# The root of the gates on ScalarE and VectorE in place of GpSimd, and gate rows ahead of the next weights

## The chip, the cores and the metric

One core of a Trainium2 chip runs the whole program. The time is that of the device in microseconds, from launch to end; the profile's span runs from the first to the last instruction. Five engines work side by side and wait for each other by semaphores: TensorE (PE, its weight loads PEld), VectorE (DVE), ScalarE (ACT), GpSimd (POOL), and SyncE (SP), which issues nearly all transfers. TensorE's clock has two levels, 2.4 and 1.2 GHz; the profile gives the granted part of full speed.

## The reference, cut to what matters

The program is a stack of four blocks of cross attention and feed-forward over 1024 tokens of width 256. The change lies in the last feed-forward, a mixture of 32 experts of which each token uses 8:

```python
scores = jax.nn.sigmoid(logits)                      # tokens x 32
sb = scores + gate_bias
...                                                  # two of four groups, then the best 8
wsel = jnp.take_along_axis(scores, topi, axis=1)
wsel = wsel / wsel.sum(-1, keepdims=True) * ROUTED_SCALE      # 2.5
cw = jnp.zeros((T, E), jnp.float32).at[jnp.arange(T)[:, None], topi].add(wsel)
x_lat = x @ fc1_w.T
h = relu2(jnp.einsum('tl,eil->eti', x_lat, w1))      # relu2: the square of the relu
h = h * cw.T[:, :, None]
y_lat = jnp.einsum('eti,eli->tl', h, w2)
routed = y_lat @ fc2_w.T
shared = relu2(x @ shared_up_w.T) @ shared_down_w.T
return (shared + routed).reshape(orig_shape)
```

## The kernel before, in words

The order of the work is written by hand, engine by engine, with a wait ahead of each instruction that needs one. In the last feed-forward it goes like this.

**Routing.** ScalarE takes exp(-logits) into `lb` (128 tokens to a partition, 8 tiles x 32 experts = 256 columns). VectorE adds 1, takes the reciprocal (L1888, `sig`), adds the bias, and picks the experts with a row of small operations up to a mask `rep` (L1926). As the hidden values are squared after the gate is multiplied in, the gate itself enters by its square root. VectorE forms `lc` = `lb` x (sum of the chosen scores) / 2.5, the inverse of each gate (L1928 to L1930), and releases `lread`; GpSimd raises it to the power -1/2 (L568) and releases `root`; VectorE multiplies by the mask (L1932) and releases `gates`. TensorE then transposes the gates (L1056), ScalarE copies them out of PSUM, and SP stores them to DRAM (L388), from where a row of one expert can be spread over all partitions.

**Shared expert.** In the meantime TensorE works on the shared expert in eight chunks: products up, ScalarE's relu (L1398) and square (L1402), products down. It runs two chunks up ahead. The transposes of the gates stand in its order behind the fifth product down, ScalarE's copy of them behind the sixth square.

**Routed experts.** 32 experts, each for two halves of 512 tokens, make 64 units, eight to a group. Of each unit TensorE does three products up (`up_7`) and three down (`down_7`), as values are split in a high and a low part. VectorE's L1953 takes the relu and multiplies by the gates' root (`mid_t`), ScalarE squares it twice (L1420, L1421), VectorE makes the remainder (L1942). Gates of an expert lie in one of four buffers (two in `early`, two in `late`), filled by `gates_in_7` (L385, 512 KB); a buffer is free when the expert four places before it has been gated by L1953.

**Weights.** A chunk j holds the weights of two experts (256 KB), in one of two places of `wring` (L380). ScalarE makes the high parts (L1107) and GpSimd the remainders (`remainders_7`, L575). `weights_7(j)` may issue only when GpSimd has made the remainders of chunk j - 2. GpSimd's remainders of the first two chunks stand in its order behind the power.

**SP's order in the loop** is what the second half of the change touches:

```python
for j in range(2, E3 // 2):
    if j + 1 < E3 // 2:
        weights_7(j + 1)
    gates_in_7(2 * j)
    gates_in_7(2 * j + 1)
```

Everything on SP is issued in this order, so a transfer of gates can stand behind the wait of the weights ahead of it.

Of the kernel before, what the change touches and what calls it, by code (L numbers as in the profile page):

```python
# [23 lines left out]
ALU = mybir.AluOpType  # L24
ACT = mybir.ActivationFunctionType
# [3 lines left out]
P = 128  # L29
B, S, D = 16, 64, 256  # L30
TOK = B * S
NT = TOK // P
# [14 lines left out]
E3, LAT3, SH3, G3 = 32, 128, 512, 4  # L47
TOP3, TOPG3, SCALE3 = 8, 2, 2.5
# [63 lines left out]
class Chain:  # L112
# [9 lines left out]
    def link(self, ins):  # L122
        ins.then_inc(self.sem, 1)
        self.n += 1
        self.eng.wait_ge(self.sem, self.value())
# [11 lines left out]
def flamingo_kernel(nc, x_in, ctx_in, ctxT_in, rows_in, early_in, late_in, w1_in, w2_in, w3_in,  # L137
                    mask1_in, mask2_in, identb_in, sel0_in, sel1_in, sel3_in, out):
    with ExitStack() as stack:
        def sb(name, shape, dt=F32):  # L140
            return stack.enter_context(nc.sbuf_tensor(name, shape, dt))
# [44 lines left out]
        mhalf = sb("mhalf", [P, 32])  # L186
# [10 lines left out]

        SCR = 18 * NT * E3
        lg, la, lb, lc, ld, top8 = (kpair[:, SCR + n * NT * E3:SCR + (n + 1) * NT * E3] for n in range(6))
        gsc = sb("gsc", [P, NT * G3])  # L200
        gsd = sb("gsd", [P, NT * G3])
        rk, rk2 = (kpair[:, at:at + NT * G3 * G3] for at in (SCR + 6 * NT * E3, SCR + 6 * NT * E3 + NT * G3 * G3))
        red = sb("red", [P, NT])
# [78 lines left out]
        def cw_rows(c):  # L282

            out_, at = [], c * P
            while at < (c + 1) * P:
                e = min(at // I1, E1)
                end = (c + 1) * P if e == E1 else min((e + 1) * I1, (c + 1) * P)
                out_.append((at - c * P, end - at, e))
                at = end
            return out_  # L290
# [37 lines left out]
        @block.sync  # L328
        def _(sp):

            first = sum(ECOL["wk0"])
            sp.dma_start(early[:, 0:first], early_in[:, 0:first]).then_inc(s_first, 16)
            sp.dma_start(ctxT[:, :, 0:HALF], ctxT_in[:, :, 0:HALF]).then_inc(s_first, 16)
            sp.dma_start(ctxT[:, :, HALF:TOK], ctxT_in[:, :, HALF:TOK]).then_inc(s_early, 16)
            sp.dma_start(early[:, first:EN], early_in[:, first:EN]).then_inc(s_early, 16)
            sp.dma_start(rows[:, :], rows_in.partition_broadcast(P)).then_inc(s_rows, 16)
            sp.dma_start(late[:, :], late_in).then_inc(s_late, 16)
            for dst, src in ((identb[:, :], identb_in), (sel0[:, :], sel0_in), (sel1[:, :], sel1_in),
                             (m8[:, :, :], mask1_in), (mraw[:, :], mask2_in),
                             (ctx[:, :, :], ctx_in)):  # L340
                sp.dma_start(dst, src).then_inc(s_misc, 16)

            f3, f5, f7 = Fs[3], Fs[5], Fs[7]

            def gates_in(n):
                half = n // C1
                for r, rows_, e in cw_rows(n % C1):
                    sp.dma_start(CW[r:r + rows_, n % 4, :],
                                 gates_dram[e:e + 1, half * HALF:(half + 1) * HALF].partition_broadcast(rows_)
                                 ).then_inc(cw_land[n % 4], 16)  # L350

            for n in range(FF[3]):
                if n >= 2:
                    sp.wait_ge(f3["up_lo"], n - 1)
                    sp.wait_ge(f3["down_lo"], n - 1)
                sp.dma_start(wring[:, n % 2, 0:W1COLS], w1_in[n % C1]).then_inc(f3[f"land{n % 2}"], 16)
                if n == 2:
                    sp.wait_ge(f3["gT_ready"], 1)
                    sp.dma_start(gates_dram, gF).then_inc(s_stored, 16)
                    sp.wait_ge(s_stored, stored_base + 16)  # L360
                    for m in range(4):
                        gates_in(m)
                elif n >= 4:
                    sp.wait_ge(f3["mid"], n - 3)
                    gates_in(n)
            for n in range(FF[5]):
                if n < 2:
                    sp.wait_ge(f3["up_lo"], FF[3] - 1 + n)
                    sp.wait_ge(f3["down_lo"], FF[3] - 1 + n)
                else:  # L370
                    sp.wait_ge(f5["up_lo"], n - 1)
                sp.dma_start(wring[:, n % 2, 0:W2COLS], w2_in[n % C2]).then_inc(f5[f"land{n % 2}"], 16)
            sp.wait_ge(f5["up_lo"], FF[5])
            for c in range(2):
                sp.dma_start(wring[:, c, 0:2 * W3COLS], w3_in[c]).then_inc(f7[f"land{c}"], 16)

            def weights_7(j):
                sp.wait_ge(f5["up_lo"], FF[5] + j - 1)
                sp.wait_ge(f5["down_lo"], FF[5] + j - 1)
                sp.dma_start(wring[:, j % 2, 0:2 * W3COLS], w3_in[j]).then_inc(f7[f"land{j % 2}"], 16)  # L380

            def gates_in_7(e):
                if e >= 4:
                    sp.wait_ge(f7["act"], 2 * (e - 4) + 2)
                sp.dma_start(CW7[e % 4], gates7_dram[e:e + 1, :].partition_broadcast(P)).then_inc(cw_land[e % 4], 16)  # L385

            sp.wait_ge(f7["gT_ready"], 1)
            sp.dma_start(gates7_dram, gF7).then_inc(s_stored, 16)  # L388
            sp.wait_ge(s_stored, stored_base + 32)
            for e in range(4):  # L390
                gates_in_7(e)
            weights_7(2)
            for j in range(2, E3 // 2):
                if j + 1 < E3 // 2:
                    weights_7(j + 1)
                gates_in_7(2 * j)
                gates_in_7(2 * j + 1)
            for t in range(NT):
                sp.wait_ge(Fs[8]["resid"], NT + t + 1)
                sp.dma_start(out[:, t, :], x[:, t, :]).then_inc(s_out, 16)  # L400
            sp.wait_ge(s_out, 16 * NT)
# [3 lines left out]
        def _(pool):  # L405
# [105 lines left out]
            for stage in range(3):  # L511
                n = (1 << stage) * D
                u = src.rearrange("p (a two n) -> p a two n", two=2, n=n)
                v = dst.rearrange("p (a two n) -> p a two n", two=2, n=n)
# [49 lines left out]
            ln(7)  # L564

            f5, f7 = Fs[5], Fs[7]
            pool.wait_ge(f7["lread"], 1)
            pool.tensor_tensor(lc[:, :], lc[:, :], mhalf[:, 0:1].to_broadcast([P, NT * E3]), ALU.pow).then_inc(f7["root"], 1)  # L568
            pool.wait_ge(A[6]["pv_full"], NT)

            def remainders_7(c, at):
# [533 lines left out]
        def _(act):  # L1105
            def copy(o, i):
                return nc.scalar.activation(o, i, ACT.Copy)  # L1107
# [59 lines left out]
            for s in range(NT + 2):  # L1167
                t = s
                if t < NT:
                    for h in range(2):  # L1170
                        act.wait_ge(a["sc_free"], 2 * t + h + 1)
                        v = probs[:, t % 2, h * HALF:(h + 1) * HALF]
# [56 lines left out]
            f = Fs[1]  # L1229
# [25 lines left out]
            f = Fs[3]  # L1255
# [124 lines left out]
            f = Fs[7]  # L1380
# [13 lines left out]
            for n in range(FF[8]):  # L1394
                act.wait_ge(f8["up"], n + 1)
                if n >= 2:
                    act.wait_ge(f8["h"], n - 1)
                nc.scalar.activation(sbuf_s[:, n % 2, :], ps[:, 4 + n % 2, :], ACT.Relu).then_inc(f8["act"], 1)  # L1398
                act.wait_ge(f8["act"], n + 1)
                if n >= 2:  # L1400
                    act.wait_ge(f8["down"], n - 1)
                nc.scalar.activation(sbuf_h[:, n % 2, :], sbuf_s[:, n % 2, :], ACT.Square).then_inc(f8["h"], 1)  # L1402
                if n == 5:
                    act.wait_ge(f["gT_full"], 1)
                    copy(gF7.rearrange("p (a n) -> p a n", a=2), ps[0:E3, 6:8, :]).then_inc(f["gT_ready"], 1)
# [31 lines left out]
        def _(v):  # L1437
            ch = Chain(v, s_dve)
            link = ch.link
# [144 lines left out]
            def view(buf, e):  # L1584
                return buf[:, 0:NT * e].rearrange("p (t e) -> p t e", t=NT)

            def over(small, e):
                return small.unsqueeze(2).to_broadcast([P, NT, e])
# [52 lines left out]
            f = Fs[1]  # L1641
# [240 lines left out]
                    ln_norm(7, t - 1)  # L1882

            f7, f8 = Fs[7], Fs[8]
            sig, sbv, mk, rep = la, lg, lc, ld
            v.wait_ge(f7["e"], 1)
            link(v.tensor_scalar(lb[:, :], lb[:, :], 1.0, 1e37, ALU.add, ALU.min))
            link(v.reciprocal(sig[:, :], lb[:, :]))  # L1888
# [37 lines left out]
            link(v.tensor_tensor(rep[:, :], rep[:, :], mk[:, :], ALU.not_equal))  # L1926
            link(v.tensor_tensor(mk[:, :], sig[:, :], rep[:, :], ALU.mult))
            link(v.tensor_reduce(red[:, :], view(mk, E3), AX.X, ALU.add))  # L1928
            link(v.tensor_scalar(red[:, :], red[:, :], 1.0 / SCALE3, None, ALU.mult))
            v.tensor_tensor(view(mk, E3), view(lb, E3), over(red[:, :], E3), ALU.mult).then_inc(f7["lread"], 1)  # L1930
            v.wait_ge(f7["root"], 1)
            v.tensor_tensor(rep[:, :], rep[:, :], mk[:, :], ALU.mult).then_inc(f7["gates"], 1)  # L1932

            def shared_residual(t):

# [128 lines left out]
```

## Time and profile before

| What | Value |
|---|---|
| median of 3 runs | 911.57 us (910.29 to 913.41) |
| the profiled execution's own time | 912.13 us |
| its span | 909.9 us |
| busy share of the span: PE, PEld, DVE, ACT, POOL | 83%, 64%, 63%, 45%, 39% |
| mean granted clock of TensorE | 0.874 |
| chain that ended last, by engine | PE 43%, DVE 25%, POOL 11%, ACT 8%, issue 8%, DMA 4% |

A busy share is a mean over four blocks with different limits; the chain names, from the end backwards, what each step waited for. "issue" in it is time in which an engine waited for nothing that the profile shows.

### The profile page before, as it was taken

How to read it: one execution, taken by the hardware profiler on the slowest of the kernel's cores; microseconds unless marked ns; L12 is line 12 of the kernel's file. 1: busy time of each engine (PE TensorE's matmuls, PEld its weight loads, DVE VectorE, ACT ScalarE, POOL GpSimd, SP SyncE). 2: the span in 40 equal slices, each digit the busy share in tenths (PEclk: the TensorE clock that was granted, in tenths of full speed). 3: DMA queues.
4: the chain of work that ended last, by engine and by line, in shares of the span. 5: the costliest groups of instructions: out<-in, count | busy, mean ns of one | idle time of the engine just before them, and what ended most of it. 6: DMA issues, size and time to landing. Idle time of an engine off the chain costs nothing.

```text
span 909.9 us, 14736 instructions
## 1 busy us (share of the span) xinstructions
PE 753.9 (83%) x5352; PEld 584.5 (64%) x5352; DVE 574.3 (63%) x1169; ACT 411.0 (45%) x784; POOL 355.4 (39%) x400
## 2 busy tenths in 40 slices
PE   5888769498889999989999988498838994199997
PEld 4666635366668888778777667287727963077775
DVE  4769432751788886866778647635883460078886
ACT  2443111225345657545554535244355331058885
POOL 5101420342885554724445513434210109912331
PEclk9969669659999999989999979699955588599999
DMA  9500000001435454423333100011000000056663
GB/s 365 183 1 1 1 0 1 1 0 34 139 124 165 149 171 145 145 87 116 117 116 111 47 24 24 24 38 32 1 0 4 4 1 0 5 166 227 220 213 122
DMA packets 29053, 75.65 MB, mean 83 GB/s; under 512 B 3877, under 2 KB 5053, under 8 KB 28477
## 3 DMA queue, kind: packets, MB, share of 16 engines
q1 hardware_dynamic: 28844, 73.74, 24.8%
q0 software_dynamic: 144, 1.05, 0.3%
q8 instruction: 41, 0.67, 0.3%
q14 instruction: 24, 0.19, 0.1%
HBM read 73.49 MB, written 1.28 MB: 82 GB/s over the span
## 4 chain that ended last, share of the span: by engine, by line
PE 43%; DVE 25%; POOL 11%; ACT 8%; issue 8%; DMA 4%; DVEq 0%; SPq 0%; POOLq 0%; ACTq 0%
PE ps L589 39%; POOL kpair L568 5%; DMA early<-gates_rows 3%; DVE mid_t L1953 2%; DVE xn L1447 2%; DVE x L1525 2%; ACT probs_r L1107 2%; POOL ctx L474 2%; DVE st L1528 2%; DVE hid_h L1748 1%; DVE hid_h_r L1629 1%; POOL probs_r L451 1%; DVE mid_t L1742 1%; DVE vpair L1496 1%; DVE early L1802 1%
## 5 line engine op out<-in xcount | busy, mean ns | idle before, releaser
L589 PE MATMUL ps<-qT_r,probs_r 128*128 128x512 f32 x768 | 231.3, 405 | 7.8 <-POOL probs_r L451 5.0
L589 PEld LDWEIGHTS ps<-qT_r,probs_r 128*128 128x128 f32 x768 | 144.2, 192 | 42.1 <-POOL probs_r L451 7.4
L451 POOL TENSOR_TENSOR probs_r<-wring,probs_r 128x512 fp32r<-128x512 f32 x72 | 99.6, 1383 | 45.3 <-ACT probs_r L1107 44.1
L589 PE MATMUL ps<-probs_r 128*128 128x512 f32 x288 | 106.2, 410 | 11.2 <-DVE hid_h_r L1629 10.6
L1107 ACT ACTIVATE probs_r<-wring 128x256 fp32r<-128x256 f32 (+1 forms) x160 | 80.2, 504 | 49.3 <-PE ps L589 41.8
L429 POOL TENSOR_SCALAR ve<-mv 128x1 f32<-128x1 f32 x64 | 15.9, 248 | 202.2 <-DVE mv L1529 198.1
L589 PE MATMUL ps<-xn_r,probs_r 128*128 128x512 f32 x288 | 91.5, 400 | 0.0
L1629 DVE TENSOR_TENSOR hid_h_r<-hid_h,probs_r 128x512 fp32r<-128x512 f32 x72 | 58.4, 811 | 41.8 <-ACT probs_r L1107 41.5
L458 POOL TENSOR_TENSOR probs_r<-wring,probs_r 128x256 fp32r<-128x256 f32 x56 | 48.4, 864 | 84.0 <-ACT probs_r L1107 83.3
L589 PEld LDWEIGHTS ps<-probs_r 128*128 128x128 f32 x288 | 55.5, 193 | 29.5 <-DVE hid_h_r L1629 17.5
L1206 ACT ACTIVATE act_s<-ps 128x512 f32<-128x512 f32 x72 | 43.1, 598 | 60.2 <-PE ps L589 59.6
L1742 DVE TENSOR_TENSOR mid_t<-kpair,ps 128x512 f32<-128x512 f32 x56 | 38.0, 679 | 42.1 <-PE ps L589 22.5
L589 PEld LDWEIGHTS ps<-xn_r,probs_r 128*128 128x128 f32 x288 | 55.8, 194 | 12.9
L589 PE MATMUL ps<-kpair_r,probs_r 128*128 128x512 f32 x192 | 56.2, 401 | 7.4 <-DVE kpair_r L1942 5.9
L1107 ACT ACTIVATE probs_r<-hid_h 128x512 fp32r<-128x512 f32 x72 | 45.0, 626 | 34.3 <-DVE hid_h L1748 31.8
L575 POOL TENSOR_TENSOR probs_r<-wring,probs_r 128x256 fp32r<-128x256 f32 x32 | 29.5, 921 | 75.7 <-ACT probs_r L1107 75.4
L589 PE MATMUL ps<-hid_h_r,probs_r 128*128 128x512 f32 x144 | 58.0, 403 | 0.0
L1420 ACT ACTIVATE kpair_r<-mid_t 128x512 fp32r<-128x512 f32 x64 | 40.2, 628 | 19.8 <-DVE mid_t L1953 18.3
L568 POOL TENSOR_TENSOR kpair<-kpair,mhalf 128x256 f32<-128x256 f32 x1 | 41.1, 41140 | 20.4 <-DVE kpair L1930 20.4
L1748 DVE TENSOR_TENSOR hid_h<-mid_t,act_s 128x512 f32<-128x512 f32 x56 | 42.5, 759 | 8.5 <-ACT act_s L1206 6.7
L589 PEld LDWEIGHTS ps<-kpair_r,probs_r 128*128 128x128 f32 x192 | 34.1, 188 | 21.2 <-DVE kpair_r L1942 12.4
L1942 DVE TENSOR_TENSOR kpair_r<-kpair,kpair_r 128x512 fp32r<-128x512 f32 x64 | 44.5, 696 | 3.8 <-ACT kpair L1421 1.4
(260 smaller groups left out, 1429.5 us busy)
## 6 DMA issues: line engine op xcount, KB each, us to landing
wring<-w_dram SPq DMA_DIRECT2D x56, 384.0 KB, 3.1
wring<-w_dram SPq DMA_DIRECT2D x32, 256.0 KB, 2.6
early<-gates_rows SPq DMA_DIRECT2D x16, 512.0 KB, 4.6
late<-gates_rows SPq DMA_DIRECT2D x16, 512.0 KB, 5.4
kpair<-gates_rows SPq DMA_DIRECT2D x28, 256.0 KB, 3.4
late<-late_dram SPq DMA_DIRECT2D x1, 5243.0 KB, 25.6
kpair<-gates_rows SPq DMA_DIRECT2D x8, 224.0 KB, 3.4
kpair<-gates_rows SPq DMA_DIRECT2D x8, 192.0 KB, 3.3
```

Source lines behind the costliest of these rows:

```text
L451: pool.tensor_tensor(WL[:, n % 2, 0:W2COLS], wring[:, n % 2, 0:W2COLS], WH[:, n % 2, 0:W2COLS], ALU.subtract).then_inc(Fs[l]["up_lo"], 1)
L458: pool.tensor_tensor(WL[:, n % 2, W2COLS:W1COLS], down_weights(l, n), WH[:, n % 2, W2COLS:W1COLS], ALU.subtract).then_inc(Fs[l]["down_lo"], 1)
L568: pool.tensor_tensor(lc[:, :], lc[:, :], mhalf[:, 0:1].to_broadcast([P, NT * E3]), ALU.pow).then_inc(f7["root"], 1)
L575: pool.tensor_tensor(W7[1][:, c, w], wring[:, c, w], W7[0][:, c, w], ALU.subtract).then_inc(f5[part + "_lo"], 1)
L589: return pe.matmul(o, lhsT, rhs, start=start, stop=stop, skip_group_check=True)
L1107: return nc.scalar.activation(o, i, ACT.Copy)
L1206: nc.scalar.activation(sbuf_s[:, n % 2, :], ps[:, bank, :], ACT.Silu).then_inc(f["act"], 1)
L1420: nc.scalar.activation(HH7[:, k % 4, :], sbuf_t[:, k % 2, :], ACT.Square).then_inc(Fs[5]["h_hi"], 1)
L1629: v.tensor_tensor(HL[:, n % 2, :], sbuf_h[:, n % 2, :], HH[:, n % 2, :], ALU.subtract).then_inc(Fs[l]["h_lo"], 1)
L1742: v.tensor_tensor(sbuf_t[:, n % 2, :], CW[:, n % 4, :], ps[:, 5 + 2 * (n % 2), :], ALU.mult).then_inc(f3["mid"], 1)
L1748: v.tensor_tensor(sbuf_h[:, n % 2, :], sbuf_t[:, n % 2, :], sbuf_s[:, n % 2, :], ALU.mult).then_inc(f3["h"], 1)
L1942: v.tensor_tensor(H7[1][:, k % 4, :], H7[0][:, k % 4, :], HH7[:, k % 4, :], ALU.subtract).then_inc(Fs[5]["h_lo"], 1)
```

## The change

The inverse of the gates is not formed any more. VectorE takes the reciprocal of the sum, multiplies it by 2.5, and then the scores by that, which gives the gates in `sig`. ScalarE takes their square root into `lb`, behind its fourth square of the shared expert. VectorE improves it by one Newton step, (gate / root + root) / 2, and multiplies by the mask. GpSimd's power is gone. On SP the rows of expert 2j are issued ahead of the weights j + 1, the rows of expert 2j + 1 behind them as before.

```diff
+        sig = la
...
             for j in range(2, E3 // 2):
+                gates_in_7(2 * j)
                 if j + 1 < E3 // 2:
                     weights_7(j + 1)
-                gates_in_7(2 * j)
                 gates_in_7(2 * j + 1)
...
-            pool.wait_ge(f7["lread"], 1)
-            pool.tensor_tensor(lc[:, :], lc[:, :], mhalf[:, 0:1].to_broadcast([P, NT * E3]), ALU.pow).then_inc(f7["root"], 1)
...
                 nc.scalar.activation(sbuf_h[:, n % 2, :], sbuf_s[:, n % 2, :], ACT.Square).then_inc(f8["h"], 1)
+                if n == 3:
+                    act.wait_ge(f["lread"], 1)
+                    nc.scalar.activation(lb[:, :], sig[:, :], ACT.Sqrt).then_inc(f["root"], 1)
...
-            link(v.tensor_scalar(red[:, :], red[:, :], 1.0 / SCALE3, None, ALU.mult))
-            v.tensor_tensor(view(mk, E3), view(lb, E3), over(red[:, :], E3), ALU.mult).then_inc(f7["lread"], 1)
+            link(v.reciprocal(red[:, :], red[:, :]))
+            link(v.tensor_scalar(red[:, :], red[:, :], SCALE3, None, ALU.mult))
+            v.tensor_tensor(view(sig, E3), view(sig, E3), over(red[:, :], E3), ALU.mult).then_inc(f7["lread"], 1)
             v.wait_ge(f7["root"], 1)
-            v.tensor_tensor(rep[:, :], rep[:, :], mk[:, :], ALU.mult).then_inc(f7["gates"], 1)
+            link(v.reciprocal(mk[:, :], lb[:, :]))
+            link(v.tensor_tensor(mk[:, :], mk[:, :], sig[:, :], ALU.mult))
+            link(v.tensor_tensor(mk[:, :], mk[:, :], lb[:, :], ALU.add))
+            v.scalar_tensor_tensor(out=rep[:, :], in0=mk[:, :], scalar=0.5, in1=rep[:, :], op0=ALU.mult, op1=ALU.mult
+                                   ).then_inc(f7["gates"], 1)
```

How SP's order moves, from the store of the gates on. `early` and `late` written from the gate rows are buffers of gates, `wring` is the ring of weights; `ffn5_up_lo` and `ffn5_down_lo` are GpSimd's remainders, `ffn7_act` is VectorE's L1953. Before:

```order
L388 DMA gates7_rows<-ctx 32x1024 [waits ffn7_gT_ready]
L385 DMA early<-gates7_rows 128x1024 [waits misc_landed_then_gates_stored]
L385 DMA early<-gates7_rows 128x1024
L385 DMA late<-gates7_rows 128x1024 x2
L380 DMA wring<-w3_dram 128x512 [waits ffn5_down_lo,ffn5_up_lo] x2
L385 DMA early<-gates7_rows 128x1024 [waits ffn7_act] x2
L380 DMA wring<-w3_dram 128x512 [waits ffn5_down_lo,ffn5_up_lo]
L385 DMA late<-gates7_rows 128x1024 [waits ffn7_act] x2
```

and after:

```order
L389 DMA gates7_rows<-ctx 32x1024 [waits ffn7_gT_ready]
L386 DMA early<-gates7_rows 128x1024 [waits misc_landed_then_gates_stored]
L386 DMA early<-gates7_rows 128x1024
L386 DMA late<-gates7_rows 128x1024 x2
L381 DMA wring<-w3_dram 128x512 [waits ffn5_down_lo,ffn5_up_lo]
L386 DMA early<-gates7_rows 128x1024 [waits ffn7_act]
L381 DMA wring<-w3_dram 128x512 [waits ffn5_down_lo,ffn5_up_lo]
L386 DMA early<-gates7_rows 128x1024 [waits ffn7_act]
L386 DMA late<-gates7_rows 128x1024 [waits ffn7_act]
L381 DMA wring<-w3_dram 128x512 [waits ffn5_down_lo,ffn5_up_lo]
L386 DMA late<-gates7_rows 128x1024 [waits ffn7_act]
L386 DMA early<-gates7_rows 128x1024 [waits ffn7_act]
```

Before, both experts of a pair stand behind one transfer of weights; after, one of them stands ahead of it.

ScalarE in the shared expert, whose relu is written to `act_s` and square to `hid_h`; `ctx` is the copy of the transposed gates. From the fourth chunk to that copy, before:

```order
L1398 ACTIVATE act_s<-ps 128x512 [waits ffn8_h,ffn8_up]
L1402 ACTIVATE hid_h<-act_s 128x512 [waits ffn8_down,ffn8_act]
L1398 ACTIVATE act_s<-ps 128x512 [waits ffn8_h,ffn8_up]
L1402 ACTIVATE hid_h<-act_s 128x512 [waits ffn8_down,ffn8_act]
L1398 ACTIVATE act_s<-ps 128x512 [waits ffn8_h,ffn8_up]
L1402 ACTIVATE hid_h<-act_s 128x512 [waits ffn8_down,ffn8_act]
L1107 ACTIVATE ctx<-ps 32x1024 [waits ffn7_gT_full]
```

and after:

```order
L1397 ACTIVATE act_s<-ps 128x512 [waits ffn8_h,ffn8_up]
L1401 ACTIVATE hid_h<-act_s 128x512 [waits ffn8_down,ffn8_act]
L1404 ACT_TABLE_LOAD
L1404 ACTIVATE kpair<-kpair 128x256 [waits ffn7_lread]
L1397 ACTIVATE act_s<-ps 128x512 [waits ffn8_h,ffn8_up]
L1401 ACTIVATE hid_h<-act_s 128x512 [waits ffn8_down,ffn8_act]
L1397 ACTIVATE act_s<-ps 128x512 [waits ffn8_h,ffn8_up]
L1401 ACTIVATE hid_h<-act_s 128x512 [waits ffn8_down,ffn8_act]
L1106 ACTIVATE ctx<-ps 32x1024 [waits ffn7_gT_full]
```

The root and one table load come in between the fourth and the fifth chunk; it is the only load that is added.

## Rows read from the trace of the kernel before

**Rows 1.** Chain of waits near the end: start us, us, what.
```profile
749.85 41.15 POOL kpair L568
```
**Rows 2.** Timeline around the gap: start us, us, engine, line, operation [idle before, releaser].
```profile
754.51 1.88 PE L589 MATMUL ps<-xT,late 128*128 128x512 f32 x4
...
756.22 1.89 PE L589 MATMUL ps<-late,hid_h 128*128 128x256 f32 x8
...
759.66 1.89 PE L589 MATMUL ps<-late,hid_h 128*128 128x256 f32 x8
...
792.02 1.89 PE L1056 MATMUL ps<-early,kpair 128*32 128x128 f32 x8 [30.46 <-DVE kpair L1932]
...
793.70 3.46 PE L589 MATMUL ps<-xT,late 128*128 128x512 f32 x4
...
796.94 0.80 SPq L385 DMA_DIRECT2D early<-gates_rows  x2
796.99 5.34 PE L589 MATMUL ps<-late,hid_h 128*128 128x256 f32 x24
...
803.26 0.69 DVE L1953 SCALAR_TENSOR_TENSOR mid_t<-ps,early 128x512 f32<-128x512 f32 x1 [0.23 <-PE ps L589]
```
**Rows 3.** Windows: stretch, its length, busy us of engines, granted clock, DMA share, GB/s.
```profile
761.60:792.00 30.40, 0.00 (x0) 0.00 (x0) 0.94 (x1) 0.00 (x0) 30.32 (x3) 0.57 0.00 0
792.00:793.70 1.70, 1.68 (x9) 1.24 (x9) 0.00 (x0) 0.00 (x0) 1.54 (x3) 0.50 0.00 0
...
797.00:802.00 5.00, 5.00 (x26) 4.38 (x24) 1.06 (x3) 1.23 (x2) 0.00 (x0) 1.00 0.82 229
...
815.45:898.00 82.55, 77.76 (x331) 59.81 (x329) 70.74 (x112) 69.87 (x138) 25.47 (x27) 1.00 0.62 204
```
**Rows 4.** Line L1953: what its engine waited for ahead of it (us, times).
```profile
  DMA early<-gates_rows: 6.4, 5
  DMA late<-gates_rows: 2.4, 3
```
**Rows 5.** Timeline of the units: TensorE's rows of three, VectorE's L1953, SP's weights.
```profile
815.32 0.84 PE L589 MATMUL ps<-qT_r,probs_r 128*128 128x512 f32 x3
815.45 0.68 DVE L1953 SCALAR_TENSOR_TENSOR mid_t<-ps,early 128x512 f32<-128x512 f32 x1
...
821.94 0.69 DVE L1953 SCALAR_TENSOR_TENSOR mid_t<-ps,late 128x512 f32<-128x512 f32 x1 [1.05 <-DMA late<-gates_rows]
822.12 0.84 PE L589 MATMUL ps<-qT_r,probs_r 128*128 128x512 f32 x3
...
822.64 0.33 SPq L380 DMA_DIRECT2D wring<-w_dram  x1
...
827.52 0.69 DVE L1953 SCALAR_TENSOR_TENSOR mid_t<-ps,early 128x512 f32<-128x512 f32 x1 [0.32 <-DMA early<-gates_rows]
...
898.00 0.68 DVE L1953 SCALAR_TENSOR_TENSOR mid_t<-ps,late 128x512 f32<-128x512 f32 x1
```
**Rows 6.** Timeline: a table load, VectorE's gate operations, ScalarE's fourth square.
```profile
639.16 1.28 ACT L1134 ACT_TABLE_LOAD   x1
...
736.62 1.75 DVE L1888 RECIPROCAL kpair<-kpair 128x256 f32<-128x256 f32 x1
...
749.34 0.43 DVE L1930 TENSOR_TENSOR kpair<-kpair,red 128x256 f32<-128x256 f32 x1
...
751.32 0.63 ACT L1402 ACTIVATE hid_h<-act_s 128x512 f32<-128x512 f32 x1 [1.19 <-PE ps L589]
```
**Rows 7.** Timeline: GpSimd's first four remainders and VectorE's product beside the first.
```profile
790.96 3.21 POOL L575 TENSOR_TENSOR probs_r<-wring,probs_r 128x256 fp32r<-128x256 f32 x4
791.02 0.94 DVE L1932 TENSOR_TENSOR kpair<-kpair 128x256 f32<-128x256 f32 x1 [41.25 <-POOL kpair L568]
```
**Rows 8.** Issues, 796.9 to 797.2 and 797.7 to 798.1: KB, us to landing.
```profile
early<-gates_rows SPq DMA_DIRECT2D x1, 512.0 KB, 4.4
...
late<-gates_rows SPq DMA_DIRECT2D x1, 512.0 KB, 6.3
```

More of the change, by code:

```diff
@@ L1884, in _ @@
             f7, f8 = Fs[7], Fs[8]
-            sig, sbv, mk, rep = la, lg, lc, ld
+            sbv, mk, rep = lg, lc, ld
             v.wait_ge(f7["e"], 1)
```

## The prediction

> **What bounds the kernel now.** I read the chain of waits first. Near its end one instruction stands out: the power on GpSimd (L568), 41.15 us [rows 1]. The question is what else would have filled that time. The timeline of TensorE answers it: the last product of the shared expert that may run starts at 759.66 and takes 1.89, and then nothing runs until the eight transposes of the gates at 792.02, which waited 30.46 us for VectorE's last product of the gates [rows 2]. So some 11 of the 41 us lie beside matmuls of the shared expert, and 30.5 are bare. The windows tell a second cost: in the bare stretch the granted clock falls (mean 0.57 of full speed); when work returns it is 0.50, the lower of the two levels (1.2 of 2.4 GHz), and from 797 it is full again [rows 3]. The transposes and the matmuls behind them run slowly for that: 3.46 us for four that took 1.88 before the gap [rows 2].
>
> After that the 64 units run (one expert for one half of the tokens each, eight to a group). There I read what a unit's first operation (L1953) waited for: rows of gates that land too late, 6.4 us in five places and 2.4 us in three [rows 4]. The timeline of one group shows both kinds [rows 5]: the unit at 821.94 waits 1.05 us for the third expert's gates, the one at 827.52 another 0.32 for the next group's first. Both transfers were issued directly behind one of weights (the issue at 822.64 is such a one), whose turn comes when GpSimd has made the remainder of an older chunk. Where nothing waits, TensorE's rows of three matmuls follow each other without a gap: from 815.32 to 822.12 there are ten steps of 0.68 us, so a unit of six matmuls takes 1.36 at least. I take that as the floor of the loop.
>
> **The change, part by part.** *The root.* Removed: 41.14 us on GpSimd. Added to the path of the gates: on VectorE a reciprocal of 128x8 ahead of the release, for which 0 and the 1.75 us of a reciprocal of 128x256 are the bounds (I take 0.3, as it has a thirty-second part of the elements); then ScalarE's table load and square root; then a reciprocal of 128x256 (1.75), two operations like L1930's (0.43 each) and one with a scalar besides (0.43 too) [rows 6]. The release was at 749.34 + 0.43 = 749.8; now it comes at 750.1, at most 751.5. ScalarE comes to the root after its fourth square, at 751.32 + 0.63 = 751.95 [rows 6], so it waits for nothing. A table load is 1.28 us; the root of 256 columns is bounded by nothing and the 0.63 of a square of 512, say 0.4: done at 753.7. VectorE then needs 1.75 + 3 x 0.43 and some 0.3 between them, so the gates stand at 757.0. TensorE asks for them at 759.66 + 1.89 = 761.55. The new path is hidden by 4.5 us of shared expert, and I cost it at nothing. Without that cover it would cost the 7 us from 750 to 757.
>
> Behind ScalarE's added wait is queued the relu and square of the fifth chunk; from 753.7 they take under 1.3 us, and TensorE needs them for the product at 759.66. That is 4.6 us of room, so nothing again.
>
> What moves on GpSimd: its first four remainders (L575), which stood behind the power, now run ahead of the release, beside VectorE's selection of the experts. That is not free for VectorE. The one place where such a remainder and a product of VectorE with two inputs in SBUF start together is 790.96 and 791.02: the product took 0.94 us [rows 7], its equal of L1930 0.43 [rows 6]. Bounds: nothing, or all of the four remainders (3.21 us), which would put the gates at 760.2. I take 0.5, as that row shows for one; it is hidden either way. The Trainium skill ("SBUF — State Buffer", Who interferes with whom) says that the two engines share a pair of ports and that, with two SBUF inputs on VectorE and a GpSimd instruction that reads SBUF, the later one is blocked for the whole of the other's instruction. The row agrees in kind (0.51 us more); by the rule the upper bound would hold, the sum would be the same, and the rival of gates that are late would be likelier.
>
> So the transposes start 30.5 us earlier. They also start at full clock, as TensorE no longer goes idle: they take 0.84 in place of 1.68 (792.02 to 793.70), and the four matmuls behind them 1.71 (754.51 to 756.22) in place of 3.29 (793.70 to 796.99) [rows 2]; the 24 after those ran at full clock already. That is 2.4 us more. Together **-32.9**.
>
> Does the first transfer of gates hold this back? From the transposes to its issue at 796.94 are 4.9 us [rows 2], 4.1 with fast transposes; its landing took 4.4 [rows 8]. So it lands 8.5 after the transposes start, and the first unit asks for it at 803.26 - 792.02 - 2.4 = 8.8. It fits by 0.3; I cost nothing, and keep 2 us for the range (the third of the four took 6.3 us to land).
>
> *The order on SP.* The gates of an even expert go ahead of the next weights, so they wait only for their buffer, which is free once the expert four places before has been gated. For the first expert of a group that is after the second unit of the group before: issued some 8 us before they are needed, where it was about 4.5 (behind the weights of 822.64, for 827.52). The third expert's are issued after the sixth unit of the group before. Both waits of rows 5 go. What is late next: the odd experts' gates, still behind GpSimd's remainder and the weights. With 822.64 + 0.33 as their issue they land at 827.4, or 829.3 by the two rows [rows 8]; they are asked for two units into the group, which without waits is 815.45 + 10 x 1.36 = 829.05. I take the first, since they are now the first gates of their burst: it fits by 1.6 us. The fourth expert's stand in the same relation. The weights lose nothing: their own wait ends later than the one now ahead of them.
>
> The size: from 815.45 to 898.00 are 55 units in 82.55 us [rows 5]. At the floor they take 55 x 1.36 = 74.8. That is **-7.7**, the most that the loop can give (the waits for gates are 6.4 + 2.4 = 8.8, of which a backlog on TensorE covered a part). The first group stays as it is, paced by VectorE's residuals of the shared expert; the tail too.
>
> **The sum.** The profiled execution took 912.13 us: 912.13 - 32.9 - 7.7 = 871.5. It lies 0.56 above the median of the three runs, which would make 871.0. I forecast **871.5**, as the loop's term is a maximum and a small wait left over is likelier than none.
>
> **Rivals.**
> 1. *The wait moves on.* The odd experts' gates come late as the even ones did. For it: by the second row of landings they miss by 0.3 us. Against it: only 256 KB of weights are now ahead of them in the burst, as ahead of the even ones before. With half of the stalls kept it is 871.5 + 3.9 = 875.4; with all 879.2.
> 2. *The gates are late once.* The four remainders and the load together use up the 4.5 us, or the first landing is 2 us late: 872.5 to 877.
> 3. *The clock takes it back: slower than before.* Place: the loop of the units. TensorE would now run for some 115 us with hardly a pause, and if the lower level were granted there, six matmuls would cost 1.36 us more per unit. It decides from 30 of the 64 units (40.6 / 1.36); with all of them it is 871.5 + 87 = 958. Against it: the clock fell in the idle stretch alone, and in the loop, with TensorE 94% busy (77.76 of 82.55), it is 1.00 [rows 3].
>
> That the change doesn't do what it says can hardly be: one table load is added, not one per unit, and the new order of SP's issues is shown above.
>
> **How the numbers follow.** Forecast 0.74; its own range is 869 to 873.5 (the lowest of the runs lies 1.3 below their median; up to 2 us of small waits are left over). Rival 1: 0.16. Rival 2: 0.07. Rival 3: 0.02. The last 0.01: something not seen hides the gain. The range of 869 to 879 holds the forecast and nearly all of rivals 1 and 2. No change within 0.3% (2.7 us, about what a measurement of this kernel can tell) has that last case alone. Faster 0.97, same 0.01, slower 0.02.
>
> **What would show it.** Right: the transposes of the gates follow the product before them within 0.5 us, at 761 to 762; the clock is 1.00 from there to the end of the loop; the last unit starts near 898.0 - 40.6 = 857.4; no unit waits over 0.5 us for gates. Wrong: an idle TensorE ahead of the transposes (the new path is longer than counted); VectorE waiting for a second or fourth expert's gates (rival 1); units above 1.36 us without any wait (the floor is misread).

## The result, and the profile after

The changed kernel takes 867.97 us (median of 4 runs, 865.32 to 870.10) against 910.93 for the kernel before in the same set (4 runs, 907.05 to 913.41): ratio 0.953, interval 0.949 to 0.957. The direction and the size were forecast, but 867.97 lies a microsecond below the range of 869 to 879, so the prediction as a whole failed. The profiled execution took 870.10 us, with a span of 868.3; its time is 42.0 us shorter than that of before, where 40.6 were forecast.

The timeline around the former gap (start, length, engine, line, operation, idle time ahead and its releaser) answers to [rows 1, 2, 6]:

```profile
751.63 1.28 ACT L1404 ACT_TABLE_LOAD   x1
...
752.92 0.42 ACT L1404 ACTIVATE kpair<-kpair 128x256 f32<-128x256 f32 x1
...
753.37 1.75 DVE L1935 RECIPROCAL kpair<-kpair 128x256 f32<-128x256 f32 x1 [2.04 <-ACT kpair L1404]
...
756.08 0.42 DVE L1938 SCALAR_TENSOR_TENSOR kpair<-kpair 128x256 f32<-128x256 f32 x1
...
759.32 1.89 PE L588 MATMUL ps<-late,hid_h 128*128 128x256 f32 x8
...
761.05 1.03 PE L1055 MATMUL ps<-early,kpair 128*32 128x128 f32 x8
...
761.92 1.88 PE L588 MATMUL ps<-xT,late 128*128 128x512 f32 x4
...
763.64 5.34 PE L588 MATMUL ps<-late,hid_h 128*128 128x256 f32 x24
...
769.91 0.69 DVE L1960 SCALAR_TENSOR_TENSOR mid_t<-ps,early 128x512 f32<-128x512 f32 x1 [0.23 <-PE ps L588]
```

The gates stand at 756.5; TensorE comes to them at 761.05 without a pause. From the transposes to the 24 matmuls it takes 2.59 us (761.05 to 763.64), where it took 4.97 (792.02 to 796.99) at the lower clock. The windows (length, busy time of PE, PEld, DVE, ACT and POOL, granted clock, DMA share, GB/s), which answer to [rows 3], say the same of the whole rest:

```profile
741.00:761.00 20.00, 20.00 (x67) 12.42 (x67) 12.78 (x46) 10.26 (x19) 3.07 (x4) 1.00 0.00 0
761.00:769.00 8.00, 8.00 (x38) 6.25 (x37) 1.41 (x3) 3.23 (x5) 0.00 (x0) 1.00 0.43 120
769.00:782.10 13.10, 11.04 (x46) 8.15 (x46) 11.70 (x21) 8.78 (x16) 1.02 (x1) 1.00 0.73 258
782.10:856.30 74.20, 74.20 (x329) 61.45 (x328) 70.65 (x111) 69.71 (x139) 27.13 (x27) 1.00 0.66 219
```

TensorE is busy for 74.20 us out of 74.20 in the loop, at full clock, and pauses in the first group only. What L1960, the L1953 of before, waited for [rows 4] has no transfer in it any more:

```profile
its engine sat idle before it (us, times) until:
  PE ps L588: 1.4, 7
```

### The profile page after: what moved, and what is told of

Same layout as the page of the kernel before. It is cut to its first block, busy times and chain, and to the rows that moved or that the text cites. A ratio compares the mean times of both kernels' runs of the same rounds, so it can differ in the third digit from the quotient of the medians.

```text
span 868.3 us, 14741 instructions
## 1 busy us (share of the span) xinstructions
PE 747.6 (86%) x5352; PEld 584.2 (67%) x5352; DVE 578.1 (67%) x1173; ACT 412.1 (47%) x786; POOL 315.9 (36%) x399
## 3 DMA queue, kind: packets, MB, share of 16 engines
q0 software_dynamic: 144, 1.05, 0.3%
## 4 chain that ended last, share of the span: by engine, by line
PE 57%; DVE 24%; ACT 7%; POOL 6%; issue 4%; DMA 1%; DVEq 0%; POOLq 0%; ACTq 0%
PE ps L588 54%; DVE x L1527 2%; DVE xn L1449 2%; ACT probs_r L1106 2%; DVE st L1530 2%; POOL ctx L475 2%; DVE hid_h L1750 1%; DVE hid_h_r L1631 1%; POOL probs_r L452 1%; DVE mid_t L1744 1%; DVE vpair L1498 1%; PE ps L605 1%; DVE early L1804 1%; ACT kpair L1366 1%; DMA x<-x_dram 1%
## 5 line engine op out<-in xcount | busy, mean ns | idle before, releaser
L588 PE MATMUL ps<-kpair_r,probs_r 128*128 128x512 f32 x192 | 54.4, 392 | 2.5 <-issue 1.6
L588 PE MATMUL ps<-xT,late 128*128 128x512 f32 x88 | 44.2, 639 | 1.1 <-ACT gT L1106 1.1
L1449 DVE TENSOR_SCALAR xn<-x,mv,rstd 128x256 f32<-128x256 f32 x64 | 39.2, 620 | 7.7 <-POOL rstd L431 7.7
```

The lines of the kernel that those rows point to most:

```text
L588: return pe.matmul(o, lhsT, rhs, start=start, stop=stop, skip_group_check=True)
L1449: v.tensor_scalar(xn[:, t, :], x[:, t, :], mv[:, t, 0:1], rstd[:, t:t + 1], ALU.subtract, ALU.mult).then_inc(ln_xn, 1)
```

## The experiments

To read a few microseconds out of runs that differ by as many, I divide each profiled execution at four places that every kernel has: VectorE's reciprocal of the routing (L1888 before; 128x256), the first unit, the ninth and the last (starts of the unit's first operation). Each row is one execution; the kernels with the root behind the fifth square, with both experts' rows ahead and with the remainders held ran only once. All in us:

| Kernel | start to reciprocal | to 1st unit | to 9th | to last | to the end of the span | its time less its span |
|---|---|---|---|---|---|---|
| before | 736.6 | 66.64 | 12.19 | 82.55 | 11.9 | 2.2 |
| before, again | 735.2 | 66.98 | 12.19 | 81.97 | 12.0 | 2.1 |
| changed | 736.0 | 33.95 | 12.19 | 74.21 | 12.0 | 1.8 |
| changed, again | 730.6 | 33.97 | 12.19 | 74.18 | 12.0 | 1.8 |
| changed, third time | 732.9 | 33.76 | 12.20 | 74.20 | 12.0 | 1.8 |
| root alone | 731.7 | 33.78 | 12.20 | 81.36 | 12.0 | 1.7 |
| order alone | 737.2 | 66.81 | 12.19 | 74.21 | 12.0 | 2.1 |
| root after the 6th square | 735.4 | 36.22 | 12.19 | 74.20 | 12.0 | 1.8 |
| root after the 5th square | 736.2 | 33.91 | 12.20 | 74.21 | 12.0 | 1.8 |
| both experts' rows ahead | 738.7 | 33.75 | 12.20 | 74.19 | 12.0 | 1.8 |
| remainders held | 734.3 | 34.29 | 12.19 | 74.21 | 12.0 | 1.8 |
| residuals spread | 731.8 | 34.42 | 12.25 | 74.22 | 12.0 | 1.8 |
| residuals late | 738.3 | 33.79 | 10.33 | 74.33 | 12.5 | 1.8 |

### The changed kernel again, and the kernel before again

> The changed kernel once more, nothing edited. Theory: against the profiled execution of before the changed one is 42.0 us shorter (912.13 to 870.1); 33.0 come from the gap and the clock behind it, 8.3 from the loop of the units, 0.4 from stages ahead of the routing that the change doesn't touch and 0.4 from what lies around the span. The last two are the spread of single executions, so here the first vector operation of the shared expert's corrections (741.2 in the profile of before, 740.8 after) should come at 740.8 give or take 2, the loop from the 9th to the 64th unit at 74.2 again within 0.3, and the ratio at 0.954 give or take 0.003. Rival: the change makes earlier stages faster too; then the ratio is 0.951 or less and the routing begins 1 us or more before 740.5 in every profile of a kernel with the change, and not in those without it.

Ratio 0.952 (0.949 to 0.955), median 868.0 of 6. The stretch behind the reciprocal repeats within 0.05 us, but the reciprocal comes 5.4 us earlier, well past the 2 I allowed. The code up to there is the same, so this is no effect of the change. By the starts of the same operations of VectorE the lead builds up in the first 420 us, and from there on it stays at 5.4. Two windows of TensorE in that part (length, busy time, granted clock, DMA share, GB/s) show a difference in the clock, first of the changed kernel, then of its repetition:

```profile
80.00:100.00 20.00, 15.80 (x198) 0.83 0.01 2
160.00:200.00 40.00, 27.49 (x153) 0.61 0.00 1
```
```profile
80.00:100.00 20.00, 15.34 (x183) 0.91 0.01 2
160.00:200.00 40.00, 29.64 (x159) 0.66 0.00 1
```

In both stretches the repetition was granted more of the clock. That the clock makes up the whole of the 5.4 us is not shown. To see whether the kernel before spreads in the same way:

> The kernel before, nothing edited. So far single executions of code that is the same up to the routing reach VectorE's reciprocal of the routing at 736.6 and 737.2 (power on GpSimd) and at 736.0, 730.6, 731.7 and 735.4 (new root). Theory: that is the spread of the granted clock in the first 240 us, not the change; this one lands anywhere between 730 and 738, and the stretch from that reciprocal to the first unit is 66.7 us within 0.2. The ratio is 1.000 within its interval. Rival: the change makes the stages ahead of the routing some 3 us faster; then this one lies at 736 to 738 again.

Ratio 0.998 (0.996 to 1.001), 12 runs from 902.02 to 913.21. Its reciprocal comes at 735.2: inside the band, not at 736 to 738 as the rival has it, though one execution can't settle much. The two stretches that the change touches repeat (66.98; the loop 81.97, 0.6 less than the first time).

> The changed kernel a third time. What can be read from the traces as due to the change (from the routing's reciprocal to the last unit, and around the span) is 41.4 us, which is a ratio of 0.9545 to 909.9; the first two sets of runs gave 0.9531 and 0.9518. Theory: the difference is the spread of the stages ahead, so all runs together come closer to 0.954. Rival: 0.952 or less once more, so 2 us more are gained ahead of the routing.

Ratio 0.955 (0.952 to 0.958). All 16 runs of the changed kernel have a mean of 867.7, the 54 runs of the kernel before in all sets (12 of them the repetition above) one of 909.9: 42.2 us, 0.954. The traces account for 41.3 (mean of the columns behind the reciprocal, 175.4 less 134.1). The 0.9 left over is within what means of 16 runs with a deviation of 2.1 can tell, and the reciprocals with the new root lie from 730.6 to 738.7, around those without it (735.2 to 737.2). That the change speeds up the stages ahead of the routing is not shown; a gain of some tenths there isn't excluded.

### Each half alone

The root alone undoes this piece of the change, the order alone keeps only this piece:

```diff
             for j in range(2, E3 // 2):
+                gates_in_7(2 * j)
                 if j + 1 < E3 // 2:
                     weights_7(j + 1)
-                gates_in_7(2 * j)
                 gates_in_7(2 * j + 1)
```

> The new root alone, the order of the transfers as in the kernel before. Theory: the two parts lie one behind the other and add up, so the gap and the clock give 33 us and the loop of the units keeps its 82.5 us with waits for gates of 8 to 9 us: ratio 0.9635 (878 where before is 911). Rival: the late gates were only a late start of the first transfers behind the power, and with an early root the loop runs at 74.5 also in the old order: ratio 0.955.

> The new order of the transfers alone, the power on GpSimd kept. Theory: the loop from the 9th to the 64th unit falls from 82.5 to 74.2 us and nothing else moves: ratio 0.991 (903). Rival, that the loop needs the remainders of the first chunks early as well: over 77 us in the loop, ratio 0.994 or more.

Root alone: 0.959 (0.957 to 0.962); order alone: 0.988 (0.986 to 0.991). Read by stretches, the root gives 33.0 us and leaves the loop at 81.36; the order gives 7.8 to 8.3 us in the loop and nothing elsewhere. The halves add up within the tenths by which the loop of the old order differs from run to run (82.55, 81.97, 81.36). Both rivals fall. The ratio of the root alone lies below the 0.9635 that I expected: its profiled execution comes to the reciprocal at 731.7, 4.9 us ahead of the first one of before, in stages that this half doesn't touch. What L1960 waited for with the root alone:

```profile
its engine sat idle before it (us, times) until:
  DMA late<-gates_rows: 7.2, 6
  DMA early<-gates_rows: 0.8, 3
...
```

The sum of the waits is 8.0 as against 8.8 in [rows 4]. Here most of it falls on the third expert of a group; so it does in the repetition of the kernel before (8.1 for late, 0.4 for early), so which expert waits is not an effect of the root. The late gates belong to the order of SP's issues, not to the late start.

### How much cover the new root has

```diff
-                if n == 3:
+                if n == 5:
                     act.wait_ge(f["lread"], 1)
```

> The changed kernel with the root behind ScalarE's sixth square in place of its fourth. This measures the cover. Theory: the gates are ready 4.2 us ahead of the transposes (756.5 against 760.8), and the sixth square ends 6.9 us after the fourth, so the gates come 2.7 us too late: TensorE idles 2.5 to 3 us ahead of the transposes, the clock stays at 1.00, and the whole is 2.7 us longer than the changed kernel (ratio to before near 0.957). Rival: ScalarE's copy or another wait hides it, less than 1 us longer; or the pause drops the clock and costs 5 or more.

The stretch to the first unit is 36.22 where it was 33.95: 2.3 us more, somewhat under the 2.5 to 3 that I expected. The ratio, 0.954 (0.950 to 0.958), can't tell that from the changed kernel's. The timeline shows TensorE's pause, and the window in it the clock:

```profile
762.27 0.42 DVE L1938 SCALAR_TENSOR_TENSOR kpair<-kpair 128x256 f32<-128x256 f32 x1
762.75 1.05 PE L1055 MATMUL ps<-early,kpair 128*32 128x128 f32 x8 [2.23 <-DVE kpair L1938]
```
```profile
761.20:762.70 1.50, 0.00 (x0) 1.00 0.00 0
```

Eight transposes take 1.05, not the 1.89 of [rows 2]: this pause did not bring the clock down. One place earlier (`n == 4`):

> The changed kernel with the root behind ScalarE's fifth square. With it behind the fourth the gates are ready 4.3 us ahead of the transposes, behind the sixth TensorE waited 2.2 us for them. Theory: the fifth square ends 3.4 us later than the fourth, so the gates are ready about 0.9 us ahead and nothing changes: reciprocal of the routing to first unit 33.9 us within 0.2 (33.95 and 33.97 with the fourth, 36.2 with the sixth). Rival: any part of the slack is needed, then over 34.5.

33.91: nothing lost. So the cover ends between the fifth and the sixth square; behind the fourth, where the change puts the root, 4.5 us of it are unused.

### What the odd experts' gates cost

```diff
             for j in range(2, E3 // 2):
                 gates_in_7(2 * j)
+                gates_in_7(2 * j + 1)
                 if j + 1 < E3 // 2:
                     weights_7(j + 1)
-                gates_in_7(2 * j + 1)
```

> The changed kernel with the gate rows of both experts of a pair ahead of the next weights. It asks whether the odd experts' rows, still behind the weights, cost anything. Theory: they land in time already, so the 9th to the 64th unit take 74.2 us as before within 0.2, with no wait for gates or weights. Rival: they hold the loop back by parts; then it falls below 73.9. Second rival: the weights, now behind the wait for the odd buffer, come late: over 75 and waits of ScalarE for the ring.

74.19, no wait for gates or weights. The rows of the odd experts already land in time. In the changed kernel those of a fourth expert are issued at 784.59 and land 4.4 us later, 1.1 us ahead of their unit at 790.09.

### What GpSimd's remainders take from VectorE

```diff
             pool.wait_ge(A[6]["pv_full"], NT)
+            pool.wait_ge(f7["lread"], 1)
```

> The changed kernel, with GpSimd's first remainders held until VectorE releases the root. It measures what they take from VectorE beside them. Theory: the second input of VectorE's small products meets GpSimd's reads; 0.84, 0.71 and 0.78 us for three products of 128x128 fall back to 0.29, so from the reciprocal of the routing to the release it takes about 13.2 us (12.7 before plus 0.4 for the added steps) in place of 15.4; nothing of it shows in the reciprocal to the first unit, 33.9. Rival: the longer products come from something else and stay.

From the reciprocal to the release it is 13.8 us (734.25 to 748.08), with the remainders beside it 15.4 (735.96 to 751.33). The small products show why. With the remainders running, from the changed kernel's timeline:

```profile
741.64 3.30 POOL L574 TENSOR_TENSOR probs_r<-wring,probs_r 128x256 fp32r<-128x256 f32 x4 [12.58 <-ACT probs_r L1106]
741.84 0.62 DVE L1902 TENSOR_TENSOR gsc<-kpair 128x32 f32<-128x32 f32 x1
742.49 0.84 DVE L1907 TENSOR_TENSOR kpair<-gsc 128x128 f32<-128x128 f32 x1
743.26 0.28 DVE L1908 TENSOR_TENSOR kpair<-gsc 128x128 f32<-128x128 f32 x1
743.57 0.71 DVE L1909 TENSOR_TENSOR kpair<-kpair,rows 128x128 f32<-128x128 f32 x1
744.32 0.78 DVE L1911 TENSOR_TENSOR kpair<-kpair 128x128 f32<-128x128 f32 x1
```

and without, from this experiment's (one line further down in the file):

```profile
740.48 0.20 DVE L1903 TENSOR_TENSOR gsc<-kpair 128x32 f32<-128x32 f32 x1
740.71 0.29 DVE L1908 TENSOR_TENSOR kpair<-gsc 128x128 f32<-128x128 f32 x1
...
741.24 0.29 DVE L1910 TENSOR_TENSOR kpair<-kpair,rows 128x128 f32<-128x128 f32 x1
741.57 0.29 DVE L1912 TENSOR_TENSOR kpair<-kpair 128x128 f32<-128x128 f32 x1
```

Four of the five products became longer, by 0.42, 0.55, 0.42 and 0.49 us: four remainders of 3.3 us together cost VectorE 1.9 us. The release shows only 1.5 of them, because in this experiment VectorE waited 0.38 us for ScalarE ahead of these products. All of it is hidden: the first unit comes no earlier for it (34.29; seven executions with the root behind the fourth square lie between 33.75 and 34.42).

### TensorE's last pauses

In the first group VectorE also adds four residuals of the shared expert, and TensorE stands still for 2 us. Two attempts to get them out of the way:

```diff
-                    if first and k < 4:
-                        shared_residual(4 + k)
+                    if first and k % 2:
+                        shared_residual(4 + k // 2)
```

> The changed kernel, with the shared expert's last four residuals behind the second, fourth, sixth and eighth unit of the first group in place of the first four. Theory: TensorE idles 2 us in the first group, as VectorE takes 1.9 us a unit there where TensorE needs 1.36; spread out, VectorE takes 1.2 and 1.7 in turn, and the first group falls from 12.2 to about 11 us: 1 us less from the routing's reciprocal to the last unit (119.3 in place of 120.35), too little for the ratio to tell (0.951 to 0.954). Rival: the residuals displace VectorE's remainders all the same, 12.2 stays or grows.

No gain: 86.47 us from the first to the last unit, where 85.4 were expected. The first and the ninth unit start at

```profile
766.20 1.29 DVE L1960 SCALAR_TENSOR_TENSOR mid_t<-ps,early 128x512 f32<-128x512 f32 x2 [0.23 <-PE ps L588]
...
778.45 0.68 DVE L1960 SCALAR_TENSOR_TENSOR mid_t<-ps,early 128x512 f32<-128x512 f32 x1
```

(the first row holds two units). The first group takes 12.25 us, as the rival had it, and the rest 74.22: VectorE has the same work to do in the same group. Ratio 0.952 (0.949 to 0.955), which shows nothing here. The second attempt takes the four out of the group, behind the last remainder of the last unit:

```diff
-                    if first and k < 4:
-                        shared_residual(4 + k)
...
             hidden_lo_7(FF[7] - 1, 7)
+            for t in range(4, NT):
+                shared_residual(t)
```

> The changed kernel, with the shared expert's last four residuals moved out of the first group to behind the last unit, where VectorE waits 1.92 us for TensorE. Spreading them within the group gave nothing (86.47 us from the first to the last unit in place of 86.40). Theory: without them VectorE takes 1.2 us a unit, TensorE's pauses of the first group go, and from the first to the last unit it takes 85.2 us or less (63 units of 1.36 would be 85.7, the last ones go faster), with the tail behind the last unit at 12.0 us as before: 1.2 us or more less in all. Rival: the residuals at the end push the last ones out, tail 13 or more, nothing gained.

```profile
772.08 1.29 DVE L1960 SCALAR_TENSOR_TENSOR mid_t<-ps,early 128x512 f32<-128x512 f32 x2 [0.23 <-DVE x L1527]
...
782.41 0.69 DVE L1960 SCALAR_TENSOR_TENSOR mid_t<-ps,early 128x512 f32<-128x512 f32 x1
```

The first group takes 10.33 us in place of 12.19. From the first to the last unit it is 84.66 us, 1.74 less, and 12.46 behind it, 0.47 more: the residuals do not fit the pause fully. Behind the reciprocal the profiled execution takes 132.7 us where the changed kernel takes 133.9 to 134.1. The runs (median 866.91, ratio 0.953, 0.949 to 0.957) can't tell so little; by its trace it is the fastest of the versions, by 1.3 us.

## Why the prediction was right or wrong

**The gap and the clock: right.** Forecast -32.9 us up to the first unit. Between reciprocal and first unit it is 66.64 less 33.95, 32.7, of which 2.4 (4.97 less 2.59) are the clock. But for the remainders below, its steps held: gates ready at 756.5 (forecast 757.0; 20.5 us behind the reciprocal as against 20.4), TensorE at the transposes without a pause at 761.05 (761 to 762), transposes of 0.87 us up to the next row (0.84), clock 1.00 throughout, the relu behind the root not missed. The root's cover of 4.5 us is measured by moving the root: one square later costs nothing, two cost 2.3.

**The remainders beside VectorE: too small, and hidden.** I took 0.5 us from the one row [rows 7]; the products became 1.9 longer, between the bounds of 0 and 3.21. The release came at 751.33, 0.3 us before ScalarE took up the root, so it delayed nothing. The Trainium skill ("SBUF — State Buffer", Who interferes with whom) states the mechanism: a VectorE instruction with two inputs in SBUF and a GpSimd instruction that reads SBUF contend, and the one that comes second is blocked until the first is done. The trace of the changed kernel agrees: each of the four lengthened products ends 0.07 to 0.15 us behind the remainder beside which it started, and the fifth, L1908, started 0.01 us ahead of its remainder, stayed at 0.28, and that remainder took 0.87 in place of 0.73 to 0.74. VectorE pays for what is left of each remainder when it comes to it, and so less than the 3.21 of the upper bound.

**The order on SP: the mechanism right, the size 0.6 short.** Forecast -7.7, measured 82.55 less 74.21, 8.3 (7.8 against the repetition of the kernel before). The term was called "the most that the loop can give", and that was wrong. The floor of 1.36 us a unit was right: from the 25th unit on, groups start 10.88 us apart, eight times 1.36. But I applied it to VectorE's starts from the ninth unit to the last. In the changed kernel's trace VectorE starts the ninth unit 1.02 us behind the start of that unit's last product up, and the last unit 0.43 behind; so 327 matmuls start in between, not the 330 of 55 units, and at 0.227 us each they are the 74.2. VectorE's residuals in the first group are only a small part of that: with them out of the group (residuals late) the stretch is 74.33. The odd experts' gates fit, as the likeliest case had it; rival 1 fell. So did rival 2, as the first unit waited for no gates, and rival 3, as the clock was 1.00 in the loop. The last unit starts at 856.3 where 857.4 was forecast; 0.7 of that is the earlier start of the routing.

**The time that the sum starts from, and the range: the step that failed.** The sum took one profiled execution, 912.13 us, as the time of the kernel before. The mean of that kernel over 54 runs is 909.9, 2.2 less; the median of the three runs known then, 911.57, was 1.7 too high as well. I saw that the profiled execution lay 0.56 above the median and forecast 871.5 all the same, not 871.0. I gave nothing to what lies around the span, which fell from 2.2 to 1.8. And I ended the range at 869, because "the lowest of the runs lies 1.3 below their median". Three runs don't show the spread: repeated executions of the code ahead of the routing differ by up to 8 us, and runs of the changed kernel go from 864.25 to 872.58.

From 871.5 to 867.7, the mean of the 16 runs of the changed kernel, are 3.8 us. The starting time makes up 2.2 of them. The terms of the change make up 0.7 (41.3 read off the traces, 40.6 forecast): 0.4 around the span and some 0.4 in the loop, less 0.1 behind the last unit. The last 0.9 are not explained; they are within the noise of the means. The first set's median, 867.97, is 0.3 above that mean. A lower end at 866 would have been in keeping with the runs.

## What to carry to other kernels

Here a long instruction on a slow engine cost what was left of it once the other work that could run had run out, and then the clock that the idle TensorE lost: 33 of the 41 us together, 2.4 of them for the clock. (After 30 us of idling the granted clock was 0.50; a pause of 2.2 us left it at 1.00.) Its replacement may be a good deal longer in steps so long as it ends ahead of the cover; how far ahead is found by moving it later until it shows. In a queue that issues in order, put the transfer that waits for the earlier event first: here gates behind the weights' wait inherited that wait, 8 us in all. And a forecast to within 0.3% needs the spread of many runs, not of three.

## What the runs showed of the hardware that was not expected

Every kernel with the power on GpSimd has 2.1 to 2.2 us between its span and its time, every one without it 1.7 to 1.8, the order alone among the former. What this 0.4 us is stays open. The granted clock differs from execution to execution of the same code in the early stages (0.83 and 0.91 between 80 and 100 us), and the start of the routing lies anywhere from 730.6 to 738.7. In all nine executions with the remainders beside the selection, a product of VectorE that starts behind a remainder of GpSimd ends right after it: 0.07 us after with 128x32, 0.15 with 128x128; the 128x256 of [rows 7] ends 0.28 after.
